# A GRU recurrence with a transformer block behind it, one core: the recurrence's opening loads, first gates and input buffers rearranged

## The chip, the cores and the metric

The kernel runs on one core of a Trainium2 chip. The metric is device time in microseconds from launch to the last store. The kernel before took 3069.19 us (median of 3 runs, 3068.69 to 3070.87).

## What is computed

`x` is [64, 64, 512] (batch, steps, features), `cond_2048` is [64, 512]. A GRU runs over the 64 steps with `cond` as its initial state, and its states are added to `x`; an adaLN transformer block follows, whose six modulation vectors come from the same `cond`. Cut to what matters here:

```
def cell(h, x):
    gi = x @ W_ih + b_ih                      # [64,512] @ [512,1536]
    gh = h @ W_hh + b_hh
    i_r, i_z, i_n = split(gi); h_r, h_z, h_n = split(gh)
    r = sigmoid(i_r + h_r); z = sigmoid(i_z + h_z)
    n = tanh(i_n + r * h_n)
    return (1 - z) * n + z * h
x = x + scan(cell, cond, x over its 64 steps)
shift1, scale1, gate1, shift2, scale2, gate2 = split(cond @ ada_w + ada_b)   # ada_w [512, 3072]
x = x + gate1 * attention(ln(x) * (1 + scale1) + shift1)
x = x + gate2 * ffn(ln(x) * (1 + scale2) + shift2)
```

All is float32.

## The kernel before

The change touches `recurrence` alone; `transformer` comes behind it in a block of its own, and starts when every queue and engine of the recurrence is done.

**Layout.** The 64 batch rows and the 512 features of a state are folded onto 128 partitions: partition `c * 64 + b` holds features `c * 256` to `c * 256 + 255` of batch row `b`. So the state `h`, the gates and the biases are tiles of [128, 256]. `fold(c)` gives the partitions and columns of half `c`, and every transfer between such a tile and memory is written as two, one for each half (64 rows of 1 KB).

**A pair of steps.** Steps are taken two at a time (32 pairs). `x_pair` holds the two steps' inputs, step `e` on partitions `e * 64` to `e * 64 + 63` (64 rows of 2 KB each). TensorE turns it (`turn_x`, into `ps_xT`), ScalarE and VectorE make of it a rounded half and a rest (`xT_hi`, `xT_lo`), and `project_x` multiplies it by `W_ih`, in three products, for both steps at once. `project_h` multiplies the turned state `hT` by `W_hh`, for the gates R, N and Z in that order. VectorE and ScalarE then do the cell, VectorE writes `h`, TensorE turns it (`turn_h`), and GpSimd adds the residual `x_res` into `xh` (`add_res`). The products with `W_ih` for the pair ahead are spread between the steps, so that TensorE has work while the cell is computed.

**SyncE's queue, in order.** The state `cond`, the first `x_pair`, four slices of `W_ih` (128 rows of 6 KB each, into `gru_raw`), four of `W_hh` (into `whh`), the first `x_res`; then, once all of `W_ih` has been split (`s_whi`, `s_wlo`), the six parts of `ada_w` (6 MB in all, over the place of `W_ih`'s raw slices). Then for each step: wait for `xh`, store it, load the `x_res` of the next pair, and on the even step wait for `turn_x` and load the next-but-one `x_pair` (lines 151 to 162).

**ScalarE's queue, in order.** Twelve bias transfers (six tiles by two halves), the first copies, the second pair's `x_pair` (line 247), the four roundings of `W_ih` (line 250), the copies of the first R product, then the biases of `ada_w`: `adab_col`, six transfers that take every 128th number (512 rows of 4 bytes each, line 253), and `adab_gate` (line 256); and only then the first steps' work.

The first step waits for all four slices of `W_hh`, which share the semaphore `s_whh`.

Of the kernel before, what the change touches and what calls it, by code (L numbers as in the profile page):

```python
# [5 lines left out]
ALU = mybir.AluOpType  # L6
# [25 lines left out]
def recurrence(nc, x, cond, w_ih, w_hh, b_ih, b_hh, ada_w, ada_b, res_dram, gate_dram, adaT, ident):  # L32
# [15 lines left out]
    with ctx:  # L48
# [14 lines left out]
        gru_raw = raw[:, 0:KC * G3].rearrange("p (c n) -> p c n", n=G3)  # L63
# [3 lines left out]
        x_pair = sb("x_pair", [P, D])  # L67
# [13 lines left out]

        adab_col = sb("adab_col", [P, 6, KC])
# [11 lines left out]
        s_wraw = [sem(f"s_wraw{c}") for c in range(KC)]  # L94
        s_whh = sem("s_whh")
        s_whi, s_wlo = sem("s_whi"), sem("s_wlo")
        s_bias_in, s_bias, s_h0 = sem("s_bias_in"), sem("s_bias"), sem("s_h0")
        s_xpair, s_xres = sem("s_xpair"), [sem(f"s_xres{d}") for d in range(2)]
# [12 lines left out]
        s_adab, s_condT, s_gate_st = sem("s_adab"), sem("s_condT"), sem("s_gate_st")  # L111

# [16 lines left out]
        def _(sp):  # L129
            def load_res(p, d):  # L130
                for c in range(2):
                    parts, cols = fold(c)
                    sp.dma_start(x_res[d][parts, :], x[:, 2 * p + d, cols]).then_inc(s_xres[d], 16)

            for c in range(2):
                parts, cols = fold(c)
                sp.dma_start(h[1][parts, :], cond[:, cols]).then_inc(s_h0, 16)
            for e in range(2):
                sp.dma_start(x_pair[e * B:(e + 1) * B, :], x[:, e, :]).then_inc(s_xpair, 16)
            for c in range(KC):  # L140
                sp.dma_start(gru_raw[:, c], w_ih[c * P:(c + 1) * P, :]).then_inc(s_wraw[c], 16)
            for c in range(KC):
                sp.dma_start(whh[:, c], w_hh[c * P:(c + 1) * P, :]).then_inc(s_whh, 16)
            for d in range(2):
                load_res(0, d)
            sp.wait_ge(s_whi, KC)
# [4 lines left out]
            for s in range(T):  # L151
                p, d = s // 2, s % 2
                sp.wait_ge(s_xh, s + 1)
                for c in range(2):
                    parts, cols = fold(c)
# [10 lines left out]
            for d in range(2):  # L166
                sp.wait_ge(s_store[d], 32 * PAIRS)
# [3 lines left out]
        def _(pool):  # L171
# [13 lines left out]
            def add_res(s):  # L185
                p, d = s // 2, s % 2
                pool.wait_ge(s_h, s + 1)
                pool.wait_ge(s_xres[d], 32 * (p + 1))
                wait(pool, s_store[d], 32 * p)
# [3 lines left out]
            pool.wait_ge(s_bias_in, 12 * 16)  # L193
# [22 lines left out]
        def _(act):  # L216
            for tile, b, g in ((bias_r, b_ih, R), (bias_r_hh, b_hh, R), (bias_n, b_ih, N), (bias_hn, b_hh, N),
                               (bias_z, b_ih, Z), (bias_z_hh, b_hh, Z)):
                for c in range(2):
# [19 lines left out]

            take_hT(0)  # L240
# [3 lines left out]
            act.wait_ge(s_xtr, 1)  # L244
            take_xT()
            for e in range(2):
                act.dma_start(x_pair[e * B:(e + 1) * B, :], x[:, 2 + e, :]).then_inc(s_xpair, 16)
            for c in range(KC):
                act.wait_ge(s_wraw[c], 16)
                nc.scalar.copy(wih_hi[:, c, :], gru_raw[:, c]).then_inc(s_whi, 1)  # L250
            take_gi(R, 0)
            for i in range(6):
# [27 lines left out]
        def _(dve):  # L280
# [31 lines left out]
            for s in range(T):  # L312
# [30 lines left out]
                if s + 1 < T:  # L343
                    take_hT(s + 1)
# [914 lines left out]
```

## Time and profile before

| | us |
|---|---|
| median of 3 runs | 3069.19 |
| the profiled execution's own time | 3067.07 |
| its span, from the first to the last instruction | 3065.2 |
| TensorE busy | 2994.4 (98%) |
| VectorE, ScalarE, GpSimd busy | 1350.3, 1041.4, 490.7 |

Rows of the timeline give the start and the length of an instruction (merged with like ones, `xN`), its engine, line, and what it writes and reads; SPq and ACTq are the queues of SyncE and ScalarE, and their length is the time that the issue took, not the transfer. `PEclk` is the clock that TensorE was granted, as a share of 2.4 GHz: 0.5 is 1.2 GHz. The DMA share is the mean busy share of the core's 16 DMA engines.

### The profile page before, as it was taken

The page shows a single profiled execution, that of the slowest core. Times are in us where ns is not written, and L with a number is a line of the kernel's source. Part 1 is how long each engine was busy: PE and PEld are TensorE (multiplying, and loading weights), DVE is VectorE, ACT ScalarE, POOL GpSimd, SP SyncE. Part 2 cuts the span into 40 slices and gives each one's busy share as a digit, 9 for nine tenths or more (in the row PEclk, how much of TensorE's full clock was granted, in tenths as well). Part 3 has the DMA queues.
Part 4 walks back from the last instruction along what each step waited for, and adds up shares of the span by engine and source line. Part 5 has one row for each costly group of instructions (what it writes and reads, how often), then busy time and mean ns, then how long its engine had stood idle before and what let it go on. Part 6 is the DMA issues. An engine that isn't in the chain of part 4 may idle for free.

```text
span 3065.2 us, 49220 instructions
## 1 busy us (share of the span) xinstructions
PE 2994.4 (98%) x20496; PEld 2379.3 (78%) x20496; DVE 1350.3 (44%) x2124; ACT 1041.4 (34%) x1808; POOL 490.7 (16%) x681
## 2 busy tenths in 40 slices
PE   6999999995999999999999999999999999999999
PEld 4766667664888888878888888888888878888887
DVE  3443444434334464463345635434464363344633
ACT  3333334333323333342223433323333342333332
POOL 1322222221000121040002202100022040002302
PEclk9999999997999999999999999999999999999999
DMA  6111111114112133141122323211133141122321
GB/s 208 39 39 42 39 42 36 41 30 119 42 46 73 59 101 103 52 138 46 53 65 83 107 83 105 85 46 60 59 96 118 49 132 45 56 63 80 110 76 62
DMA packets 169020, 224.35 MB, mean 73 GB/s; under 512 B 25568, under 2 KB 100192, under 8 KB 168800
## 3 DMA queue, kind: packets, MB, share of 16 engines
q1 hardware_dynamic: 156128, 219.86, 23.1%
q10 hardware_dynamic: 12672, 1.36, 0.4%
q8 instruction: 162, 2.65, 0.4%
q14 instruction: 58, 0.48, 0.1%
HBM read 195.74 MB, written 25.43 MB: 72 GB/s over the span
## 4 chain that ended last, share of the span: by engine, by line
issue 38%; PE 33%; POOL 4%; DMA 2%; DVE 1%; SPq 0%; ACT 0%; POOLq 0%; DVEq 0%; ACTq 0%
PE ps_u L1133 30%; PE ps_pv L1221 1%; PE ps_s L1195 1%; POOL y L932 1%; DMA gt<-gate_dram 1%; POOL y L906 1%; DMA res_dram<-xr 1%; POOL y L935 0%; PE ps_pt L1204 0%; POOL rstd L920 0%; POOL y L909 0%; PE ps_ln L1230 0%; POOL xr L926 0%; DVE wv_lo L1029 0%; POOL veps L916 0%
## 5 line engine op out<-in xcount | busy, mean ns | idle before, releaser
L1133 PE MATMUL ps_u<-xnT_hi,wq_hi 128*128 128x512 f32 x768 | 308.9, 402 | 4.6 <-DVE xnT_lo L1122 4.6
L1133 PE MATMUL ps_u<-xnT_hi,wq_lo 128*128 128x512 f32 x768 | 300.7, 392 | 0.0
L1133 PE MATMUL ps_u<-xnT_lo,wq_hi 128*128 128x512 f32 x768 | 299.9, 390 | 0.0
L906 POOL TENSOR_TENSOR y<-y,gt 128x512 f32<-128x512 f32 x32 | 45.0, 1405 | 1355.1 <-DVE y L1083 1354.0
L1000 ACT CAST at_hi<-ps_pv 128x512 fp32r<-128x512 f32 x128 | 68.7, 589 | 546.9 <-PE ps_pv L1221 546.9
L1083 DVE TENSOR_TENSOR y<-ps_u,y 128x512 f32<-128x512 f32 x192 | 131.8, 688 | 229.7 <-PE ps_u L1133 229.7
L1133 PE MATMUL ps_u<-wo_hi,at_hi 128*128 128x512 f32 x576 | 224.9, 390 | 1.8 <-issue 1.8
L1133 PE MATMUL ps_u<-wo_lo,at_hi 128*128 128x512 f32 x576 | 224.1, 389 | 0.0
L1133 PE MATMUL ps_u<-wo_hi,at_lo 128*128 128x512 f32 x576 | 224.1, 389 | 0.0
L1133 PE MATMUL ps_u<-xnT_hi,wk_hi 128*128 128x512 f32 x512 | 205.9, 402 | 0.0
L1133 PE MATMUL ps_u<-wv_hi,xnT_hi 128*128 128x512 f32 x512 | 203.2, 397 | 1.3 <-DVE wv_lo L1029 1.3
L978 ACT ACTIVATE v<-ps_u,f1b 128x512 f32<-128x512 f32 x128 | 88.2, 689 | 334.5 <-PE ps_u L1133 334.5
L1133 PE MATMUL ps_u<-xnT_hi,wk_lo 128*128 128x512 f32 x512 | 200.5, 392 | 0.0
L1133 PE MATMUL ps_u<-wv_hi,xnT_lo 128*128 128x512 f32 x512 | 199.7, 390 | 0.0
L1133 PE MATMUL ps_u<-xnT_lo,wk_hi 128*128 128x512 f32 x512 | 199.4, 390 | 0.0
L1133 PE MATMUL ps_u<-wv_lo,xnT_hi 128*128 128x512 f32 x512 | 199.2, 389 | 0.0
L1038 DVE TENSOR_TENSOR v<-ps_u,bv 128x512 f32<-128x512 f32 x128 | 87.8, 689 | 204.3 <-PE ps_u L1133 192.7
L1133 PEld LDWEIGHTS ps_u<-xnT_hi,wq_hi 128*128 128x128 f32 x768 | 144.6, 188 | 36.8 <-DVE wk_lo L1029 5.0
L1133 PEld LDWEIGHTS ps_u<-xnT_hi,wq_lo 128*128 128x128 f32 x768 | 144.6, 188 | 31.7
L1133 PEld LDWEIGHTS ps_u<-xnT_lo,wq_hi 128*128 128x128 f32 x768 | 144.9, 189 | 28.2
L962 ACT ACTIVATE kT<-ps_u,qkvb 128x512 f32<-128x512 f32 x128 | 88.1, 688 | 207.9 <-PE ps_u L1133 207.9
L1029 DVE TENSOR_TENSOR wq_lo<-raw,wq_hi 128x1024 fp32r<-128x1024 f32 x64 | 81.5, 1274 | 175.0 <-ACT wq_hi L950 174.9
(172 smaller groups left out, 6343.6 us busy)
## 6 DMA issues: line engine op xcount, KB each, us to landing
raw<-in_L_cond_qkv_w_dram SPq DMA_DIRECT2D x120, 512.0 KB, 3.7
raw<-in_L_cond_ffn_w_dram SPq DMA_DIRECT2D x64, 512.0 KB, 3.6
raw<-in_L_cond_out_w_dram SPq DMA_DIRECT2D x40, 512.0 KB, 3.5
xr<-res_dram SPq DMA_DIRECT2D x64, 256.0 KB, 2.8
x_res<-in_x_dram SPq DMA_DIRECT2D x128, 64.0 KB, 2.3
res_dram<-xh SPq DMA_DIRECT2D x128, 64.0 KB, 2.0
gt<-gate_dram SPq DMA_DIRECT2D x64, 128.0 KB, 3.2
res_dram<-xr SPq DMA_DIRECT2D x32, 256.0 KB, 2.0
```

The lines of the kernel that those rows point to most:

```text
L906: nc.gpsimd.tensor_tensor(y[:, t, :], y[:, t, :], gt[n2 % 2][:], ALU.mult).then_inc(s_gated, 1)
L932: nc.gpsimd.tensor_tensor(y[:, t, :], y[:, t, :], kT[1][:, t % FIN, :], ALU.mult).then_inc(s_end_gated, 1)
L962: nc.scalar.activation((qT, kT)[w][i % 2][:, hd, :], bank(st)[:], ACT.Identity, bias=qkvb[:, w * H + q * HQ + hd:w * H + q * HQ + hd + 1]) ...
L978: nc.scalar.activation(v_sb[n % 2][:], bank(st)[:], ACT.Gelu, bias=bias)
L1000: nc.scalar.copy(to[:, :, s, :], ps_pv[s][:].rearrange("p (x t) -> p x t", t=T)).then_inc(s_at_hi, 1)
L1029: nc.vector.tensor_tensor(dst[1], raw[n % RAW][:].rearrange("p (k n) -> p k n", k=k), dst[0].bitcast(F32), ALU.subtract).then_inc(s_w_lo, 1)
L1038: nc.vector.tensor_tensor(v_sb[t % 2][:], bank(st)[:], bv[:], ALU.add).then_inc(s_dve_took, 1)
L1083: done_y = nc.vector.tensor_tensor(y[:, t, :], bank(st)[:], bias[:] if first else y[:, t, :], ALU.add)
L1133: last = nc.tensor.matmul(bank(st)[:], a(ha, k), w(hw, k), start=(k == 0 and i == 0), stop=(k == KC - 1 and i == 2))
L1195: last = nc.tensor.matmul(ps_s[e * T:(e + 1) * T, col:col + T], q_half[:, 2 * c + e, tok:tok + T], k_half[:, 2 * c + e, tok:tok + T], star ...
L1221: last = nc.tensor.matmul(ps_pv[s][half * T:(half + 1) * T, to], v_sb[i][keys, d:d + T], pT[keys, x:x + T], start=True, stop=True)
```

## The change

Seven edits, all in `recurrence`:

1. Each pair of half transfers becomes one: `folded` views a [64, 512] matrix in memory as (half, batch row, 256 columns) and the transfer goes to all 128 partitions. That holds for the state `cond`, `x_res`, the stores of `xh`, the bias tiles (a broadcast over the batch rows inside the two halves) and, with the step in place of the half, `x_pair`. There is half the number of issues, with twice the bytes.
2. `x_pair` has two buffers, each with its own semaphore. SyncE loads the second pair behind `W_ih` (it was ScalarE), and in the steps waits for `turn_x` one pair earlier.
3. Of the eight weight slices three are under way at a time: the issue of slice `c` waits for slice `c - 3`.
4. Each `W_hh` slice has its own semaphore, and the first step's gates are computed slice by slice (`first_gates`): for slice `k` the products of R, N and Z, then slice `k + 1`.
5. `adab_col` is no longer loaded by six transfers of 4-byte rows: `adab_rows` loads `ada_b` as 24 rows of 128 numbers, TensorE turns it once behind step 1's gates into `ps_gate_n`, and VectorE copies it out.
6. `adab_gate` goes from ScalarE's queue to SyncE's, ahead of `ada_w`.
7. The first `x_pair` is loaded and turned ahead of the state.

```
-            for c in range(2):
-                parts, cols = fold(c)
-                sp.dma_start(h[1][parts, :], cond[:, cols]).then_inc(s_h0, 16)
-            for e in range(2):
-                sp.dma_start(x_pair[e * B:(e + 1) * B, :], x[:, e, :]).then_inc(s_xpair, 16)
-            for c in range(KC):
-                sp.dma_start(gru_raw[:, c], w_ih[c * P:(c + 1) * P, :]).then_inc(s_wraw[c], 16)
-            for c in range(KC):
-                sp.dma_start(whh[:, c], w_hh[c * P:(c + 1) * P, :]).then_inc(s_whh, 16)
+            def folded(rows):
+                return rows.rearrange("b (c n) -> c b n", c=2)
+
+            def load_res(p, d):
+                sp.dma_start(x_res[d][:], folded(x[:, 2 * p + d, :])).then_inc(s_xres[d], 16)
+
+            def load_pair(p):
+                sp.dma_start(x_pair[p % 2][:], x[:, 2 * p:2 * p + 2, :].rearrange("b e n -> e b n"))\
+                    .then_inc(s_xpair[p % 2], 16)
+
+            load_pair(0)
+            sp.dma_start(h[1][:], folded(cond)).then_inc(s_h0, 16)
+
+            for c in range(2 * KC):
+                if c >= 3:
+                    sp.wait_ge((s_wraw + s_whh)[c - 3], 16)
+                if c == KC:
+                    load_pair(1)
+                k = c % KC
+                to, w, s = (gru_raw, w_ih, s_wraw) if c < KC else (whh, w_hh, s_whh)
+                sp.dma_start(to[:, k], w[k * P:(k + 1) * P, :]).then_inc(s[k], 16)
+            sp.dma_start(adab_rows[:], ada_b.rearrange("(r p) -> r p", p=P)).then_inc(s_rows, 16)
             for d in range(2):
                 load_res(0, d)
...
                 sp.wait_ge(s_xh, s + 1)
-                for c in range(2):
-                    parts, cols = fold(c)
-                    sp.dma_start(res_dram[:, s, cols], xh[d][parts, :]).then_inc(s_store[d], 16)
+                sp.dma_start(folded(res_dram[:, s, :]), xh[d][:]).then_inc(s_store[d], 16)
                 if p + 1 < PAIRS:
                     load_res(p + 1, d)
                 if d == 0 and p + 2 < PAIRS:
-                    sp.wait_ge(s_xtr, p + 2)
-                    for e in range(2):
-                        sp.dma_start(x_pair[e * B:(e + 1) * B, :], x[:, 2 * (p + 2) + e, :]).then_inc(s_xpair, 16)
+                    sp.wait_ge(s_xtr, p + 1)
+                    load_pair(p + 2)
...
-                for c in range(2):
-                    first = COL[g] + c * HD
-                    act.dma_start(tile[fold(c)[0], :], b[first:first + HD].partition_broadcast(B))\
-                        .then_inc(s_bias_in, 16)
+                halves = b[COL[g]:COL[g] + D].rearrange("(c n) -> c n", c=2).unsqueeze(1).broadcast_to([2, B, HD])
+                act.dma_start(tile[:], halves).then_inc(s_bias_in, 16)
...
+            def first_gates():
+
+                pe.wait_ge(s_hT[0], 1)
+                pe.wait_ge(s_hT[1], 1)
+                pe.wait_ge(s_condT, 2)
+                for k in range(KC):
+                    pe.wait_ge(s_whh[k], 16)
+                    for g in (R, N, Z):
+                        last = project_slice(g, k)
+                        if k == KC - 1:
+                            last.then_inc(s_gate, 1)
...
+                if s == 1:
+                    pe.wait_ge(s_hn, 2)
+                    pe.wait_ge(s_rows, 16)
+                    nc.tensor.transpose(ps_gate[N][:, 0:6 * KC], adab_rows[:], ident[0:6 * KC, 0:6 * KC])\
+                        .then_inc(s_rowsT, 1)
```

How the instructions stand on SyncE's queue, in its steps. Before (the destination's shape stands behind the names; `x2` is two issues):

```order
L156 DMA res_dram<-xh0 64x256 [waits s_xh]
L156 DMA res_dram<-xh0 64x256
L133 DMA x_res0<-in_x_dram 64x256 x2
L162 DMA x_pair<-in_x_dram 64x512 [waits s_xtr]
L162 DMA x_pair<-in_x_dram 64x512
L156 DMA res_dram<-xh1 64x256 [waits s_xh]
```

and now, with the opening ahead of it (weights, and the second pair's input between them):

```order
L138 DMA x_pair0<-in_x_dram 128x1x512
L142 DMA h1<-in_cond_2048_dram 128x1x256
L151 DMA raw<-in_L0_cond_W_ih_dram 128x1536 x3
L151 DMA raw<-in_L0_cond_W_ih_dram 128x1536 [waits s_wraw0]
L138 DMA x_pair1<-in_x_dram 128x1x512 [waits s_wraw1]
L151 DMA whh<-in_L0_cond_W_hh_dram 128x1536
...
L166 DMA res_dram<-xh0 2x64x256 [waits s_xh]
L135 DMA x_res0<-in_x_dram 128x1x256
L138 DMA x_pair0<-in_x_dram 128x1x512 [waits s_xtr]
L166 DMA res_dram<-xh1 2x64x256 [waits s_xh]
```

An even step's six issues became three, and the side of a transfer that lies in memory now begins with a count of 2, as the stores' `2x64x256` shows (a load's row shows the tile's side; its memory side is 2x64x256 or 2x64x512 in the same way).

TensorE, the first step's gates. Before:

```order
L360 MATMUL ps_xT<-ident,x_pair 128x128 [waits s_xpair,s_xT_lo,s_whh,s_condT]
L360 MATMUL ps_xT<-ident,x_pair 128x128 x3
L378 MATMUL ps_gate_r<-whh,hT 64x256 [waits s_hT0]
L378 MATMUL ps_gate_r<-whh,hT 64x256 x3
L378 MATMUL ps_gate_r<-whh,hT 64x256 [waits s_hT1]
L378 MATMUL ps_gate_r<-whh,hT 64x256 x3
L378 MATMUL ps_gate_n<-whh,hT 64x256 x8
L378 MATMUL ps_gate_z<-whh,hT 64x256 x8
```

and now:

```order
L362 MATMUL ps_xT<-ident,x_pair1 128x128 [waits s_xpair1,s_xT_lo]
L362 MATMUL ps_xT<-ident,x_pair1 128x128 x3
L377 MATMUL ps_gate_r<-whh,hT 64x256 [waits s_condT,s_whh0,s_hT1,s_hT0]
L377 MATMUL ps_gate_r<-whh,hT 64x256
L377 MATMUL ps_gate_n<-whh,hT 64x256 x2
L377 MATMUL ps_gate_z<-whh,hT 64x256 x2
L377 MATMUL ps_gate_r<-whh,hT 64x256 [waits s_whh1]
```

The turn no longer waits for `W_hh`, and each slice has six products behind its own wait; gate R is complete only with the last slice.

## Rows read from the trace of the kernel before

**Rows 1.** Busy time by stretch: opening, first step, the other steps.

```profile
core 0: us, PE busy (x) PEld busy (x) DVE busy (x) ACT busy (x) POOL busy (x), PEclk, DMA share, GB/s
0.00:28.20 28.20, 11.97 (x42) 8.99 (x42) 8.51 (x8) 9.72 (x13) 2.14 (x8) 1.00 0.90 303
28.20:48.20 20.00, 13.06 (x65) 8.43 (x65) 3.81 (x9) 5.95 (x13) 1.46 (x2) 0.74 0.98 302
48.20:703.00 654.80, 652.16 (x4518) 455.97 (x4518) 260.85 (x603) 240.59 (x654) 184.98 (x252) 1.00 0.14 39
```

**Rows 2.** Timeline of the first 60 us: start us, us, engine, line, operation.

```profile
9.30 1.28 ACT L226 ACT_TABLE_LOAD   x1 [9.30 <-issue]
12.09 2.84 ACT L250 CAST wih_hi<-raw 128x1536 fp32r<-128x1536 f32 x2 [0.28 <-issue]
26.01 9.58 ACTq L253 DMA_DIRECT2D adab_col<-in_L_cond_ada_b_dram  x3
28.85 3.00 PE L378 MATMUL ps_gate_r<-whh,hT 128*64 128x256 f32 x16
31.62 2.58 PE L378 MATMUL ps_gate_n<-whh,hT 128*64 128x256 f32 x16
34.04 1.90 PE L378 MATMUL ps_gate_z<-whh,hT 128*64 128x256 f32 x16
40.11 0.58 ACT L229 CAST xT_hi<-ps_xT 128x512 fp32r<-128x512 f32 x1 [14.16 <-issue]
41.33 0.41 DVE L320 TENSOR_TENSOR ar<-ps_gate_r,gi_r 128x256 f32<-128x256 f32 x1
42.11 1.28 ACT L269 ACT_TABLE_LOAD   x1
48.16 0.33 PE L356 MATMUL ps_hT<-ident,h 128*128 128x128 f32 x1 [1.27 <-DVE h L342]
59.73 0.60 PE L360 MATMUL ps_xT<-ident,x_pair 128*128 128x128 f32 x4
```

**Rows 3.** The same view: the third issue of `adab_col`.

```profile
25.45 0.53 ACTq L253 DMA_DIRECT2D adab_col<-in_L_cond_ada_b_dram  x1
```

**Rows 4.** Instructions of tile `whh`, first 30 us: issue to landing of its four slices.

```profile
L143 SPq DMA_DIRECT2D whh<-in_L_cond_W_hh_dram x4: 438/658/817, 6.1 to 8.3; - x4
DMA to landing us min/median/max: 14.2/16.9/19.9
```

**Rows 5.** Busy time by stretch, columns as in rows 1: `ada_w` alone, then a store, two `x_res`, an `x_pair`.

```profile
30.00:40.00 10.00, 5.93 (x42) 3.41 (x38) 0.00 (x0) 0.00 (x0) 0.00 (x0) 0.84 1.10 350
403.50:404.00 0.50, 0.50 (x4) 0.37 (x3) 0.00 (x0) 0.00 (x0) 0.00 (x0) 1.00 0.55 131
405.00:405.50 0.50, 0.50 (x10) 0.29 (x6) 0.20 (x1) 0.50 (x2) 0.00 (x0) 1.00 0.42 121
418.50:419.00 0.50, 0.50 (x8) 0.35 (x6) 0.40 (x2) 0.00 (x0) 0.00 (x0) 1.00 0.50 184
```

**Rows 6.** Timeline of one pair of steps in the recurrence's middle.

```profile
402.43 1.11 SPq L156 DMA_DIRECT2D res_dram<-xh  x2
404.05 0.60 PE L360 MATMUL ps_xT<-ident,x_pair 128*128 128x128 f32 x4
413.53 1.11 SPq L156 DMA_DIRECT2D res_dram<-xh  x2
424.33 0.60 PE L360 MATMUL ps_xT<-ident,x_pair 128*128 128x128 f32 x4
```

**Rows 7.** Busy time by stretch: idle TensorE, its clock behind, the end of `ada_w`.

```profile
26.00:28.00 2.00, 0.00 (x0) 0.00 (x0) 0.00 (x0) 0.00 (x0) 1.44 (x2) 1.00 1.07 287
30.00:32.00 2.00, 2.00 (x12) 1.14 (x10) 0.00 (x0) 0.00 (x0) 0.00 (x0) 0.50 1.11 349
...
44.00:46.00 2.00, 2.00 (x6) 1.52 (x6) 0.70 (x2) 1.73 (x5) 0.51 (x1) 0.50 0.96 223
```

**Rows 8.** DMA issues from 300 to 400 us: count, KB each, median us from issue to landing.

```profile
x_pair<-in_x_dram SPq DMA_DIRECT2D x10, 128.0 KB, 2.7
```

More of the change, by code:

```diff
@@ L66, in recurrence @@
             sb(n, [P, HD]) for n in ("bias_r", "bias_z", "bias_r_hh", "bias_z_hh", "bias_n", "bias_hn"))
-        x_pair = sb("x_pair", [P, D])
+        x_pair = [sb(f"x_pair{i}", [P, D]) for i in range(2)]
         xT_hi = sb("xT_hi", [P, KC, P], F32R)
@@ L93, in recurrence @@
         s_id0, s_ident = sem("s_id0"), sem("s_ident")
[L94 to L95 removed]
+        s_wraw, s_whh = ([sem(f"s_{n}{c}") for c in range(KC)] for n in ("wraw", "whh"))
         s_whi, s_wlo = sem("s_whi"), sem("s_wlo")
         s_bias_in, s_bias, s_h0 = sem("s_bias_in"), sem("s_bias"), sem("s_h0")
[L98 removed]
+        s_xpair, s_xres = ([sem(f"s_{n}{i}") for i in range(2)] for n in ("xpair", "xres"))
         s_xtr, s_xT_hi, s_xT_lo = sem("s_xtr"), sem("s_xT_hi"), sem("s_xT_lo")
@@ L243, in _ @@
                 nc.scalar.copy(condT_v[:, i], ps_hT[i]).then_inc(s_condT, 1)
[L244 to L250, printed above, removed]
-            take_gi(R, 0)
-            for i in range(6):
-                act.dma_start(adab_col[:, i, :], ada_b[i * D:(i + 1) * D].rearrange("(k p) -> p k", p=P),
-                              allow_slow_non_contiguous=True).then_inc(s_adab, 16)
-            for i in range(2):
-                act.dma_start(adab_gate[i * B:(i + 1) * B, :],
-                              ada_b[(2 + 3 * i) * D:(3 + 3 * i) * D].partition_broadcast(B)).then_inc(s_adab, 16)
+            for k in range(KC):
+                act.wait_ge(s_wraw[k], 16)
+                nc.scalar.copy(wih_hi[:, k, :], gru_raw[:, k]).then_inc(s_whi, 1)
+            take_gi(R, 0)
             for s in range(T):
@@ L356, in turn_h, with turn_x @@
                     nc.tensor.transpose(to[:, 0:P], h[d][:, i * P:(i + 1) * P], ident[:]).then_inc(s_htr, 1)
-            def turn_x():
+            def turn_x(p):
+                pe.wait_ge(s_xpair[p % 2], 16 * (p // 2 + 1))
                 for k in range(KC):
-                    last = nc.tensor.transpose(ps_xT[:, k * P:(k + 1) * P], x_pair[:, k * P:(k + 1) * P], ident[:])
+                    last = nc.tensor.transpose(ps_xT[:, k * P:(k + 1) * P], x_pair[p % 2][:, k * P:(k + 1) * P], ident[:])
                 last.then_inc(s_xtr, 1)
@@ L369, in project_x, with project_slice @@
                     last.then_inc(s_gi_mm, 1)
+            def project_slice(g, k):
+                for c in range(2):
+                    first = COL[g] + c * HD
+                    last = nc.tensor.matmul(ps_gate[g][fold(c)[0], 0:HD], hT[:, k, :], whh[:, k, first:first + HD],
+                                            start=(k == 0), stop=(k == KC - 1))
+                return last
             def project_h(g, s):
@@ L375, in project_h @@
                         pe.wait_ge(s_hT[k], s + 1)
-                    for c in range(2):
-                        first = COL[g] + c * HD
-                        last = nc.tensor.matmul(ps_gate[g][fold(c)[0], 0:HD], hT[:, k, :], whh[:, k, first:first + HD],
-                                                start=(k == 0), stop=(k == 3))
+                    if g == N and k == 0 and s == 2:
+                        pe.wait_ge(s_cols, 1)
+                    last = project_slice(g, k)
                 last.then_inc(s_gate, 1)
+            def first_gates():
+                pe.wait_ge(s_hT[0], 1)
+                pe.wait_ge(s_hT[1], 1)
+                pe.wait_ge(s_condT, 2)
+                for k in range(KC):
+                    pe.wait_ge(s_whh[k], 16)
+                    for g in (R, N, Z):
+                        last = project_slice(g, k)
+                        if k == KC - 1:
+                            last.then_inc(s_gate, 1)
             def project_cond(i):
@@ L396, in _ @@
             pe.wait_ge(s_ident, 1)
-            pe.wait_ge(s_h0, 32)
+            turn_x(0)
+            pe.wait_ge(s_h0, 16)
             turn_h(1)
-            pe.wait_ge(s_xpair, 32)
-            turn_x()
             pe.wait_ge(s_xT_hi, 1)
@@ L405, in _ @@
                 pe.wait_ge(s_wlo, k + 1)
-                for g in range(3):
+                for g in (R, N, Z):
                     project_x(g, [k])
-            pe.wait_ge(s_condT, 2)
-            pe.wait_ge(s_whh, 16 * KC)
             for s in range(T):
```

49 lines of the change are left out of this document (29 added, 20 removed).

## The prediction

> **What bounds the kernel now.** I read the busy time by stretch first [rows 1]. From 48.2 us on TensorE is busy for 652.16 of the recurrence's 654.80 us at full clock, and no part of the transformer is touched, so nothing is to be had there, but anything that makes TensorE wait is paid in full. The DMA engines are at 0.14 of their time in the steps: plenty for 16 engines. The opening is different. In the first 28.2 us the DMA engines are at 0.90 and TensorE is busy for 11.97 us; in the next 20 us TensorE is busy for 13.06 at a mean clock of 0.74.
>
> The timeline [rows 2] shows what it waits for. `W_hh`'s last slice is issued at 8.3 us and lands 19.9 us later, at 28.2 [rows 4]; the gates follow at 28.85. Then ScalarE, whose queue holds the issues of `adab_col` and `adab_gate`, is stuck in them until 40.0 and rounds the second pair's `xT_hi` only at 40.11. So the first state is turned at 48.16, and the third pair's input at 59.73. From there the rhythm is fixed: 20.28 us a pair (404.05 to 424.33) [rows 6]. I measure the change by when that turn at 59.73 comes, and by the 29 pairs behind it whose input is still loaded in the steps.
>
> **The change, part by part.** Taken by its waits alone the opening gains. Six bias issues in place of twelve free ScalarE some 4 us earlier than 9.30 [rows 2]; six issues of `adab_col` and two of `adab_gate` leave its queue, so `xT_hi` no longer waits from 26 to 40; the table load at 42.11 gets cover; first gates slice by slice cost TensorE the same 48 records and need no idle time at the last slice. The turn of `ada_b` and its copy are two small instructions behind step 1's gates and I cost them at nothing: the input's wait below hides them, and without it they are under 0.3 us, the length of a `turn_h` matmul. The limit of three slices costs nothing while two slices (1.6 MB, 4.5 us at 350 GB/s [rows 5]) are still queued when the next is issued. SyncE's fewer issues free no one: TensorE waits for none of them in the steps.
>
> What decides is how the merged transfers are carried. Every transfer of the kernel before begins, on both sides, with a count of 64 or 128, and a store of 64 rows moves 131 GB/s in a half-microsecond window [rows 5]. With a DMA share of 0.55 that is 131 / (0.55 x 16) = 14.9 GB/s a busy engine, so some nine engines at once. The merged ones have a count of 2 at the head of their memory side. I take it that a transfer is dealt out over the engines by its outermost count: 64 or 128 go over 16 engines, 2 over two. The trace of before has no such transfer, so this is an assumption that its rows neither carry nor exclude; I give it the larger chance because the memory side is the only thing that both lists of the order show as new. The Trainium skill (DMA: Bandwidth & Descriptors, "Why a DMA increments its semaphore by 16 and not by 1") has it so: the number of engines is the largest up to 16 that divides the slowest non-1 count of both sides, which is 2 here, and they are the lowest-numbered ones. No run shown here tests that.
>
> What an engine moves, from [rows 5]: 14.9 GB/s in the store's window, 121 / (0.42 x 16) = 18.0 in `x_res`'s, 184 / (0.50 x 16) = 23.0 in the best of `x_pair`'s, 350 / 16 = 21.9 in `ada_w`'s long train. Short bursts of four rows hold much start-up, long trains little, so I take 23 and keep 18 for the range and 14.9 for a rival.
>
> *Opening.* On each of the two engines lie: `x_pair` 131 KB, `cond` 65.5, eight slices of 49.2, the second `x_pair` 131, together 721 KB; on ScalarE's queue six biases of 65.5, 393 KB in 384 rows. ScalarE's issues are held too: an issue of `adab_col` has 512 rows, 32 an engine; the third takes 0.53 us, the fourth to sixth together 9.58 [rows 2, 3], about 3 us for 32 rows. 3 us / 32 is 94 ns a row, the time of one 2 KB row of `ada_w` at 21.9 GB/s. So a queue holds some 100 to 128 rows an engine, and the engine takes rows from both queues in turn. The skill's same page ("Queues, rings and completion order") says round robin between queues; the trace agrees with its 94 ns. Of 384 bias rows about 256 must have gone before ScalarE is free. SyncE's rows up to `W_hh`'s last slice are 64 + 64 (`x_pair`, `cond`) + 64 (eight slices) + 64 (`x_pair`), 256 as well. So both come at about the same time: (721 + 262) KB / 23 GB/s + 2 us = 44.7 us. ScalarE then has its table load, three copies and `xT_hi`, and four roundings of 1.42 ahead, some 8.5 us; behind them TensorE has the last slice's nine products, the turn and the gates, some 9; and from `ar` to the turn of the state it took 6.83 us (41.33 to 48.16), of which the table load, now covered, held 1.6. That is about 67 in place of 48.16.
>
> The queue runs on meanwhile: the rest of the biases 131 KB, `x_res` 131, `adab_gate` 16, `ada_w` 393 an engine, 671 KB or 29.2 us, to 73.9. Behind it stand the first store, `x_res` and the third `x_pair`, 262 KB or 11.4 us: it lands at 85.3. That is later than the 67 + 11.57 = 78.6 at which TensorE asks, so it sets the end: 85.3 - 59.73 = **26 us lost**. This holds even if ScalarE is not held, since the bytes are the same.
>
> *Steps.* The even step's store is issued at 413.53 and the next turn of `x` comes at 424.33: 10.80 us [rows 6]. In them the two engines must move the store 65.5 KB, `x_res` 65.5 and `x_pair` 131 each: 262 KB, 11.4 us at 23 GB/s, with 1.1 us ahead (issue at 402.43, first traffic at about 403.5) and 0.2 behind: 12.7. So TensorE stands 1.9 us a pair. The second buffer of `x_pair` doesn't help, since the load is still issued behind the store. The bounds: at 18 GB/s the stop is 14.6 + 1.3 - 10.8 = 5.1 us; above 27 GB/s, which no row shows, it is 0. The odd step's 131 KB fit into the rest of the pair. TensorE's clock: a stop at 26 to 28 us was followed by 0.50 at 30 to 32 [rows 7], and the gates R and N then took 3.00 and 2.58 us where Z at full clock took 1.90 [rows 2]: 1.8 us more. I take half of that, 0.9, since this stop is a little shorter. Sum 2.8 x 29 = **81 us**.
>
> Together 26 + 81 = 107: the profiled execution's 3067.07 becomes 3174, and the median of the runs stands 2.12 us above it: 3176, given as **3175**.
>
> **The rivals.**
>
> *The count of 2 doesn't matter, all 16 engines carry a merged transfer (faster).* For it: 16 engines are used by everything seen so far. The skill's same page ("Rules for kernel authors") advises just this edit, one 128-partition transfer for two halves. Then rounding starts some 2 us earlier, TensorE's opening products end at 23.5, gates at 29, and with `xT_hi` and the table load out of the way the first state is turned at about 34. The third `x_pair` is due at 34 + 11.6 = 45.6 but stands behind `ada_w`, whose transfer ended at about 46 before (223 GB/s at 44 to 46 us [rows 7]) and has the same bytes ahead of it now: about 46.8. Gain 59.7 - 46.8 = 13 us: 3056.
>
> *Two engines, but the step's train is on time.* It decides if an engine does over 27 GB/s, or if the store's write and the loads overlap. Only the opening is paid: 3069 + 26 = 3095.
>
> *Two engines, which become the bound.* A pair needs 393 KB of each; at the store's 14.9 GB/s that is 26.4 us for 20.28: 6.1 x 29 = 177, and the opening's 1916 KB take 131 us, 71 more: 3317. Against it: the low rate comes from a burst on many engines at once.
>
> *The edits cancel out:* a few engines, or the opening alone on fewer, with 13 won and about as much lost: within 6 us of 3069.
>
> **How the numbers follow.** The forecast has 0.62, all 16 engines 0.17, on time 0.09, the bound 0.08, cancelling out 0.04. The predicted time is the forecast's, 3175. Its own range is 3125 (stop without loss of clock, a shorter opening) to 3265 (18 GB/s throughout: 5.1 x 29 = 148, opening 49). The given range goes from 3085, which takes in the second rival, to 3265; it leaves out the faster case and the bound. A change of 0.2%, 6 us, is what a measurement here can tell from none: faster 0.17, same 0.03, slower 0.80.
>
> **What would show it.** The turn of the third pair at about 85 us. In the steps a period of 22 to 24 us instead of 20.28, TensorE idle for 2 to 4 us ahead of `turn_x`, released by the DMA of `x_pair`; that load's time to landing at 9 to 13 us instead of 2.7 [rows 8]; DMA share unchanged at 0.14 but spread evenly over the pair, at some 40 to 46 GB/s whenever it is busy, never 131. ScalarE's bias issues ending near 40 us rather than 9.3. It is wrong if `x_pair` lands within 3 us of its issue: then the first rival holds, and the third turn comes at 47. It is wrong in its size if TensorE's stop is there and its clock stays at 1.00, or if the engines do another rate than 23 GB/s.

## The result and the profile after

| | before | changed |
|---|---|---|
| median of the runs, us | 3069.17 (3068.69 to 3070.87, 4 runs) | 3202.73 (3199.91 to 3206.41, 4 runs) |
| profiled execution: time, span, us | 3067.07, 3065.2 | 3199.91, 3198.1 |
| ratio to before | | 1.0435 (95%: 1.0417 to 1.0453) |

The change makes the kernel 133.6 us slower. 3175 was forecast, with 3085 to 3265 as the range.

The chain of waits is of no help here: 63% of it is "issue", time for which the profile shows no releaser. The busy time by stretch shows the places (columns as in rows 1):

```profile
core 0: us, PE busy (x) PEld busy (x) DVE busy (x) ACT busy (x) POOL busy (x), PEclk, DMA share, GB/s
0.00:28.00 28.00, 1.78 (x6) 1.01 (x6) 0.00 (x0) 0.00 (x0) 0.71 (x6) 1.00 0.53 167
28.00:48.00 20.00, 3.10 (x7) 2.48 (x8) 5.89 (x5) 8.06 (x9) 0.00 (x0) 1.00 0.47 153
...
90.00:838.00 748.00, 670.23 (x4416) 456.18 (x4412) 255.68 (x591) 235.48 (x640) 180.26 (x248) 0.96 0.10 33
838.00:3198.00 2360.00, 2316.66 (x15872) 1905.55 (x15872) 1079.97 (x1504) 784.99 (x1128) 302.99 (x416) 0.99 0.25 78
```

Two stretches are to be held against [rows 1]. In the first 28 us TensorE has 1.78 us of work where it had 11.97, and the DMA engines are at 0.53 and 167 GB/s where they were at 0.90 and 303. In the steps TensorE has 670.23 us of 748.00, where it had 652.16 of 654.80, and its mean clock is 0.96, not 1.00. The transformer's part, from 838, takes 2360 us; before it took 3065.2 - 703 = 2362 [rows 1]. Nothing came from there.

The opening, in rows of the timeline (start us, us, engine or queue, line, operation):

```profile
2.46 5.29 ACTq L229 DMA_DIRECT2D bias_n<-in_L_cond_b_ih_dram  x1
7.78 6.11 ACTq L229 DMA_DIRECT2D bias_hn<-in_L_cond_b_hh_dram  x1
12.28 1.09 PE L362 MATMUL ps_xT<-ident,x_pair 128*128 128x128 f32 x4 [12.28 <-DMA x_pair<-in_x_dram]
13.92 13.18 ACTq L229 DMA_DIRECT2D bias_z<-in_L_cond_b_ih_dram  x1
27.13 11.33 ACTq L229 DMA_DIRECT2D bias_z_hh<-in_L_cond_b_hh_dram  x1
38.49 1.28 ACT L236 ACT_TABLE_LOAD   x1 [38.49 <-issue]
41.49 5.60 ACT L255 CAST wih_hi<-raw 128x1536 fp32r<-128x1536 f32 x4
49.85 13.16 SPq L161 DMA_DIRECT2D raw<-in_L_cond_ada_w_dram  x6
56.06 0.60 PE L362 MATMUL ps_xT<-ident,x_pair 128*128 128x128 f32 x4
66.42 0.33 PE L357 MATMUL ps_hT<-ident,h 128*128 128x128 f32 x1 [1.44 <-DVE h L339]
85.17 1.09 PE L362 MATMUL ps_xT<-ident,x_pair 128*128 128x128 f32 x4 [6.86 <-DMA x_pair<-in_x_dram]
```

The first input lands at 12.28 us. ScalarE's six bias issues, some half a microsecond each when nothing is in the way, take until 38.46: four of them are held for 5 to 13 us. So rounding starts at 41.49 instead of 12.09 [rows 2], the first state is turned at 66.42 instead of 48.16, and the third pair's input at 85.17, 6.86 us after TensorE was ready, instead of at 59.73: 25.4 us lost.

In the steps, the view of waits from 100 to 800 us names one wait (us in total, times, longest; the kernel before has none for `x_pair` there):

```profile
PE ps_xT L362 <- DMA x_pair<-in_x_dram: 71.9, 29, 2.8
```

That is 71.9 / 29 = 2.48 us a pair. From 85.17 to the last such turn at 778.85 there are 29 pairs, 23.92 us each. Before, 28 pairs from 80.0 to 647.1 give a mean of 20.25 (the pair of [rows 6] has 20.28). So 3.67 us are lost a pair, 106.4 in all. With the opening's 25.4 it is 131.8 of the 132.8 us between the two profiled executions. A stop of 2.48 doesn't make 3.67. Four turns in a row, and the clock around three of them:

```profile
396.65 0.63 PE L362 MATMUL ps_xT<-ident,x_pair 128*128 128x128 f32 x4 [2.48 <-DMA x_pair<-in_x_dram]
405.64 0.52 SPq L166 DMA_DIRECT2D res_dram<-xh  x1
419.55 0.99 PE L362 MATMUL ps_xT<-ident,x_pair 128*128 128x128 f32 x4 [2.45 <-DMA x_pair<-in_x_dram]
444.06 1.09 PE L362 MATMUL ps_xT<-ident,x_pair 128*128 128x128 f32 x4 [2.43 <-DMA x_pair<-in_x_dram]
468.33 0.63 PE L362 MATMUL ps_xT<-ident,x_pair 128*128 128x128 f32 x4 [2.47 <-DMA x_pair<-in_x_dram]
```

```profile
397.00:399.00 2.00, 2.00 (x21) 1.25 (x21) 0.69 (x1) 1.65 (x5) 0.00 (x0) 1.00 0.14 49
...
420.00:422.00 2.00, 2.00 (x11) 1.10 (x11) 0.69 (x1) 1.39 (x4) 0.00 (x0) 0.50 0.14 48
...
445.00:447.00 2.00, 2.00 (x11) 1.17 (x12) 0.69 (x1) 1.78 (x5) 0.00 (x0) 0.51 0.14 48
...
469.00:471.00 2.00, 2.00 (x20) 1.35 (x22) 0.81 (x2) 1.94 (x5) 0.00 (x0) 1.00 0.14 48
```

The distances of the turns are 22.90, 24.51 and 24.27 us, and this pattern runs through the steps: TensorE always stops for some 2.45 us, and behind two stops of three it works at 1.2 GHz (0.50) for a while, which makes that pair 1.5 us longer. The turn's own row tells the same: 0.63 us long at full clock, about 1.0 at half.

What the DMA engines do from 405 to 420 us, in the DMA view (GB/s in 40 slices of 0.375 us), and TensorE in one of these microseconds:

```profile
GB/s 0 0 0 0 11 25 38 14 14 30 8 14 25 49 93 46 46 49 49 49 49 46 49 49 55 49 49 55 49 49 55 49 49 55 49 55 49 46 49 49
```

```profile
417.00:418.00 1.00, 0.10 (x1) 0.00 (x0) 0.00 (x0) 0.00 (x0) 0.00 (x0) 1.00 0.13 51
```

A share of 0.13 of 16 engines is 2.1 engines: two are busy and fourteen are not used, and TensorE is idle while they work. The even store is issued at 405.64; its traffic begins in the fifth slice, at 406.5, and is slow until about 410.5, the twelfth to fifteenth slice: 131 KB in some 4.0 us, 16.4 GB/s an engine. From there the two loads go at 49 to 50 GB/s, 25 an engine: 393 KB in 7.9 us, to 418.4. `turn_x` starts at 419.55, so some 1.1 us lie between the last bytes by these rates and the landing.

The slow start doesn't belong to stores as such. The odd step's store, issued at 415.33 while the loads are under way, and the `x_res` behind it go at the loads' rate. In the kernel with a count of 16 (below) the odd store, issued at 415.93, finds the engines idle, and is slow as well. The even store and the odd one here, and the odd one there with what follows it:

```profile
407.00:410.00 3.00, 3.00 (x29) 1.96 (x30) 0.42 (x1) 0.78 (x2) 0.96 (x2) 1.00 0.13 22
419.00:424.00 5.00, 4.45 (x26) 2.71 (x28) 0.95 (x2) 1.95 (x5) 0.73 (x1) 0.66 0.14 48
```

```profile
417.50:420.00 2.50, 2.50 (x23) 1.70 (x23) 0.69 (x1) 1.78 (x5) 0.00 (x0) 1.00 0.12 20
420.00:423.00 3.00, 3.00 (x32) 1.98 (x28) 1.42 (x4) 2.05 (x6) 1.12 (x2) 1.00 0.14 48
```

So it is a store at the head of an idle queue that is slow, with the two engines counted as busy all the while. Why is not shown.

### The profile page after: what moved, and what is told of

Its sections match the earlier page's. It is cut to its first block, busy times and chain, and to the rows that moved or that the text cites. A ratio compares the mean times of both kernels' runs of the same rounds, so it can differ in the third digit from the quotient of the medians.

```text
span 3198.1 us, 49049 instructions
## 1 busy us (share of the span) xinstructions
PE 3025.5 (95%) x20497; PEld 2388.7 (75%) x20497; DVE 1353.1 (42%) x2125; ACT 1041.3 (33%) x1808; POOL 492.0 (15%) x681
## 4 chain that ended last, share of the span: by engine, by line
issue 63%; POOL 7%; DMA 2%; PE 1%; SPq 0%; POOLq 0%; DVE 0%; ACT 0%; DVEq 0%; ACTq 0%
POOL y L956 2%; POOL y L930 1%; PE ps_u L1157 1%; POOL y L933 1%; DMA gt<-gate_dram 1%; POOL xr L950 1%; DMA res_dram<-xr 1%; POOL rstd L944 1%; POOL y L959 1%; POOL veps L940 0%; POOL shift_by L947 0%; POOL less_mean L941 0%; SPq L846 0%; DMA xr<-res_dram 0%; DMA kT<-gate_dram 0%
```

## The experiments

In each the third pair's turn of `x` (59.73 us before, 85.17 in the changed kernel) tells what the opening costs, and the distance of the turns what the steps do. With L for the third turn and P for the mean distance from it to the last, 3069.2 + (L - 59.73) + 29 x (P - 20.25) should give the time:

| kernel | L, us | P, us | by L and P | measured median | ratio to before (95%) |
|---|---|---|---|---|---|
| changed | 85.17 | 23.92 | 3201 | 3202.73 | 1.0435 (1.0417 to 1.0453) |
| all transfers in halves | 49.91 | 20.25 | 3059 | 3058.46 | 0.9966 (0.9953 to 0.9979) |
| before, steps merged | 62.32 | 23.96 | 3179 | 3178.87 | 1.0357 (1.0342 to 1.0372) |
| before, biases merged | 79.41 | 20.25 | 3089 | 3088.20 | 1.0063 (1.0048 to 1.0078) |
| `x_pair` in halves | 73.95 | 20.26 | 3084 | 3082.93 | 1.0043 (1.0026 to 1.0060) |
| `x_pair` issued first | 81.62 | 20.31 | 3093 | 3093.09 | 1.0076 (1.0061 to 1.0091) |
| stop filled with work | 86.57 | 22.93 | 3174 | 3172.33 | 1.0337 (1.0319 to 1.0354) |
| halves, no limit | 50.07 | 20.26 | 3060 | 3059.99 | 0.9967 (0.9956 to 0.9979) |
| halves, third load early | 48.12 | 20.25 | 3058 | 3057.17 | 0.9961 (0.9946 to 0.9976) |
| `x_pair` with a count of 4 | 79.78 | 20.61 | 3100 | 3100.53 | 1.0100 (1.0086 to 1.0113) |
| `x_pair` with a count of 16 | 73.21 | 20.25 | 3083 | 3081.82 | 1.0040 (1.0026 to 1.0054) |
| halves, late biases | 50.20 | 20.25 | 3060 | 3059.72 | 0.9969 (0.9957 to 0.9981) |
| the same, no limit | 49.35 | 20.26 | 3059 | 3058.40 | 0.9964 (0.9952 to 0.9977) |

The two numbers leave no kernel unexplained by more than 2 us, so what each edit did in these two places is all that it did.

**All transfers in halves.** Every merged transfer of the changed kernel is two again, everything else stays. Of the edit one of five such places:

```diff
-                sp.dma_start(x_res[d][:], folded(x[:, 2 * p + d, :])).then_inc(s_xres[d], 16)
+                for c in range(2):
+                    parts, cols = fold(c)
+                    sp.dma_start(x_res[d][parts, :], x[:, 2 * p + d, cols]).then_inc(s_xres[d], 16)
```

> Theory (only the merged transfers lose, because each is carried by two DMA engines): with every one of them in halves again, and all other edits kept, no load or store is carried by two engines, x_pair lands some 3 us after its issue, the period of a pair is 20.28 us again, and the opening shows what the other edits are worth: about 3056, 13 us under the kernel before. Rival (the other edits cost: the limit of three slices, the second input buffer, the turned bias columns): the time stays near 3200, or at least well above 3069.

3058.46: the merged transfers are the whole loss, 144 us, and the other edits together gain 10.9 (6 to 14 by the interval). The forecast's rival with 16 engines had put that at 13. What it says of the opening is there too: TensorE is fed early, and the third input stands behind `ada_w`.

```profile
25.47 0.60 PE L370 MATMUL ps_xT<-ident,x_pair 128*128 128x128 f32 x4
25.99 0.65 PE L385 MATMUL ps_gate_r<-whh,hT 128*64 128x256 f32 x4
35.82 0.33 PE L365 MATMUL ps_hT<-ident,h 128*128 128x128 f32 x1 [1.47 <-DVE h L347]
49.91 0.63 PE L370 MATMUL ps_xT<-ident,x_pair 128*128 128x128 f32 x4 [2.20 <-DMA x_pair<-in_x_dram]
```

**Only the steps' transfers merged, in the kernel before.** The three edits of the steps (store, `x_res`, `x_pair`) in the old kernel with its single `x_pair`:

```diff
-                for c in range(2):
-                    parts, cols = fold(c)
-                    sp.dma_start(res_dram[:, s, cols], xh[d][parts, :]).then_inc(s_store[d], 16)
+                sp.dma_start(folded(res_dram[:, s, :]), xh[d][:]).then_inc(s_store[d], 16)
...
-                    for e in range(2):
-                        sp.dma_start(x_pair[e * B:(e + 1) * B, :], x[:, 2 * (p + 2) + e, :]).then_inc(s_xpair, 16)
+                    sp.dma_start(x_pair[:], x[:, 2 * (p + 2):2 * (p + 2) + 2, :].rearrange("b e n -> e b n"))\
+                        .then_inc(s_xpair, 16)
```

> The kernel before with the transfers of the steps alone merged (store, x_res, x_pair from the third pair on). Theory: the whole loss of the steps comes back, with one input buffer as with two: a period of 23.9 us, 3.63 x 29 = 105 us, and 0 to 6 us in the opening for the first x_res: 3174 to 3180. Rival (part of the steps' loss comes from the second buffer's order of issue or from other edits): under 3150.

3178.87, with 23.96 us a pair. The steps' loss is whole here, so the second input buffer neither causes it nor, in this order of issues, helps against it.

**Only the biases merged, in the kernel before.**

```diff
-                for c in range(2):
-                    first = COL[g] + c * HD
-                    act.dma_start(tile[fold(c)[0], :], b[first:first + HD].partition_broadcast(B))\
-                        .then_inc(s_bias_in, 16)
+                halves = b[COL[g]:COL[g] + D].rearrange("(c n) -> c n", c=2).unsqueeze(1).broadcast_to([2, B, HD])
+                act.dma_start(tile[:], halves).then_inc(s_bias_in, 16)
```

> The kernel before with the six biases' loads alone merged. Theory: a period of 20.28 us in the steps, and an opening that is longer, since two engines have 393 KB more each to carry ahead of and between the weight slices (17 us at 23 GB/s), and ScalarE is held in its bias issues and in adab_col's behind them: W_hh's last slice at 34 to 45 us in place of 28.2, and the whole 10 to 20 us slower, 3080 to 3090. Rival (the bias loads hide beside the weights): 3069 within 3.

3088.20, 18.8 us slower, at 20.25 us a pair. Six loads that only the opening has cost this much, and ScalarE doesn't leave their issues before 30.00:

```profile
3.43 12.12 ACTq L220 DMA_DIRECT2D bias_hn<-in_L_cond_b_hh_dram  x1
15.58 10.96 ACTq L220 DMA_DIRECT2D bias_z<-in_L_cond_b_ih_dram  x1
26.57 3.43 ACTq L220 DMA_DIRECT2D bias_z_hh<-in_L_cond_b_hh_dram  x1
33.35 5.59 ACT L248 CAST wih_hi<-raw 128x1536 fp32r<-128x1536 f32 x4 [0.80 <-issue]
```

One step of the expectation did not come. `W_hh`'s last slice was to land at 34 to 45 us, but it is issued by 7.7, and the longest time to landing of the four slices is 20.2 us, so it has landed by 27.9, as before. What is late are the four roundings: they start at 33.35 instead of 12.09 [rows 2], and everything behind them moves.

**`x_pair` alone in halves, in the changed kernel.**

```diff
-                sp.dma_start(x_pair[p % 2][:], x[:, 2 * p:2 * p + 2, :].rearrange("b e n -> e b n"))\
-                    .then_inc(s_xpair[p % 2], 16)
+                for e in range(2):
+                    sp.dma_start(x_pair[p % 2][e * B:(e + 1) * B, :], x[:, 2 * p + e, :]).then_inc(s_xpair[p % 2], 16)
```

> The changed kernel with x_pair alone in halves. Theory (what two engines have to carry between the even store's issue and the next turn of x decides): store 3.9 us, x_res 2.7, the halves under 1 us and 1.3 of start-up and end are 8.9 us, under the 10.80 that are there, so TensorE doesn't stop and its clock stays at 1.00 in the steps: period 20.28; the opening keeps 12 to 20 us of its loss: 3080 to 3090. Rival (the stop needs only one merged transfer ahead of x_pair's): a stop of 1 us or more a pair and over 3110.

3082.93. The store and `x_res` are still carried by two engines, and `x_pair` waits for them there: from its issue to landing it takes a median of 5.6 us in the steps, not 2.7 [rows 8]. That is in time, so the stop is gone, and with it the fall of the clock.

**`x_pair`'s load issued ahead of the even step's store.** The same transfers on the same two engines, in another order:

```diff
+                if d == 0 and p + 2 < PAIRS:
+                    sp.wait_ge(s_xtr, p + 1)
+                    load_pair(p + 2)
                 sp.wait_ge(s_xh, s + 1)
                 sp.dma_start(folded(res_dram[:, s, :]), xh[d][:]).then_inc(s_store[d], 16)
                 if p + 1 < PAIRS:
                     load_res(p + 1, d)
-                if d == 0 and p + 2 < PAIRS:
-                    sp.wait_ge(s_xtr, p + 1)
-                    load_pair(p + 2)
```

> The changed kernel with the same merged transfers, but x_pair's load issued half a pair earlier, ahead of the even step's store and x_res, which the second buffer allows. Theory (the stop is a matter of the queue's order on two engines, not of their throughput): of 20.28 us a pair they are busy 2 x 3.9 + 2 x 2.7 + 5.1 = 18.3, x_pair has over 15 us to land, and the stop and the fall of the clock vanish: 3.6 x 29 = 105 us less, and some 6 of the opening, since the third x_pair no longer stands behind the first store: 3092 (3085 to 3100). Rival (two engines at 18.3 of 20.28 us are too full: the store or x_res becomes late instead, VectorE or POOL wait for them): a period of over 21 us, above 3115.

3093.09, at 20.31 us a pair. Instructions of `x_pair` from 100 to 800 us:

```profile
L362 PE MATMUL ps_xT<-ident,x_pair x116: 271/272/273, 103.6 to 671.0; 128*128 128x128 f32 x116
L138 SPq DMA_DIRECT2D x_pair<-in_x_dram x28: 544/846/963, 103.1 to 650.0; - x28
```

No turn is longer than 273 ns a matmul, so the clock had not fallen at any of them, and no wait for the load is listed. Two engines suffice for a pair's 393 KB each; the 110 us depended on the place of one issue in a queue. The expectation says that the second buffer allows this place, but the rows don't bear that out. With a single buffer the load has to wait only for the turn that empties it, and that comes well ahead of the even store: at 404.05 for 413.53 in the kernel before [rows 6], and here at 407.41 for 416.36, half a microsecond behind the place where the load is issued now (406.95). By these times one buffer would do too; it was not tried.

**The stop filled with work.** 16 transposes of the identity, whose result is overwritten, stand where TensorE stops:

```diff
                 if d == 0 and not last:
                     pe.wait_ge(s_xT_lo, p + 1)
+                    if p:
+                        for _ in range(16):
+                            nc.tensor.transpose(ps_xT[:, 0:P], ident[:], ident[:])
                     turn_x(p + 1)
```

> The changed kernel with 16 transposes of the identity matrix (about 2.2 us) in the place where TensorE stops for x_pair in each pair; they compute nothing that is used. Theory (of the 3.63 us lost a pair 2.48 are the stop and 1.15 the fall of TensorE's clock behind it): the stop stays, filled, the clock stays at 1.00 and the period falls from 23.91 to 22.8: 3203 - 1.15 x 29 = 3170. Rival (the longer gates behind the stop have another cause, such as the late xT): 3200 or above.

3172.33, 30.4 us less with more work. The clock stays at 1.00 behind the load:

```profile
405.90 1.91 PE L435 MATMUL ps_xT<-ident 128*128 128x128 f32 x16
408.40 0.66 PE L362 MATMUL ps_xT<-ident,x_pair 128*128 128x128 f32 x4 [0.59 <-DMA x_pair<-in_x_dram]
408.99 1.95 PE L377 MATMUL ps_gate_r<-whh,hT 128*64 128x256 f32 x16
```

```profile
408.00:410.00 2.00, 1.60 (x14) 1.15 (x16) 0.29 (x1) 0.89 (x3) 0.00 (x0) 1.00 0.14 48
410.00:412.00 2.00, 2.00 (x22) 1.34 (x20) 0.83 (x2) 1.59 (x5) 0.73 (x1) 1.00 0.14 48
```

So of the 3.67 us a pair, 22.93 - 20.25 = 2.68 are the late load and 23.92 - 22.93 = 0.99 the clock (by the measured times, with the third turn 1.4 us later in this kernel, (30.4 + 1.4) / 29 = 1.10).

**`x_pair` as one transfer with another count.** Neither splitting nor moving a transfer tells if its count of 2 is at fault or the merging. These two loads are one transfer of the same 128 rows of 2 KB, with 4 and with 16 at the head:

```diff
-                sp.dma_start(x_pair[p % 2][:], x[:, 2 * p:2 * p + 2, :].rearrange("b e n -> e b n"))\
+                s = min(2 * p, T - 4)
+                sp.dma_start(x_pair[p % 2][:], x[0:32, s:s + 4, :].rearrange("b e n -> e b n"))\
                     .then_inc(s_xpair[p % 2], 16)
```

> The changed kernel with x_pair's load still one transfer of 128 rows of 2 KB, but with a count of 4 at the head of its memory side: 32 batch rows of 4 neighbouring steps in place of 64 of 2, so the kernel projects the wrong rows of x; bytes, rows and everything else are the same. Theory (the outermost count is the number of engines): four engines carry 65.5 KB each, 2.6 us instead of 5.1, at about 98 GB/s together; the load lands about 10.5 us after the even store's issue, the stop all but vanishes, and the opening's three loads take 8 us less: 3085 to 3097. Rival (one transfer is carried by two engines because two halves were put into one, whatever its counts): 3203 as the changed kernel.

> The same with a count of 16: 8 batch rows of 16 neighbouring steps, again the wrong rows of x. Theory: all 16 engines carry it, as they do the two halves, so the time is that of the changed kernel with x_pair alone in halves, 3083, within 4 us. Rival (as for the count of 4): 3203.

3100.53 and 3081.82. With a count of 4 the load goes at 99 GB/s at a DMA share of 0.27, which is 4.3 engines; the windows ahead of and behind it, with a store and an `x_res` on two engines, have 0.14 and 49:

```profile
402.00:403.00 1.00, 1.00 (x12) 0.68 (x10) 0.18 (x1) 0.00 (x0) 0.00 (x0) 1.00 0.27 99
403.00:404.00 1.00, 1.00 (x12) 0.67 (x10) 0.79 (x3) 0.00 (x0) 0.00 (x0) 1.00 0.27 99
404.00:405.00 1.00, 1.00 (x8) 0.53 (x5) 0.76 (x3) 0.42 (x1) 0.00 (x0) 1.00 0.14 49
```

The loss shrinks to 20.61 - 20.25 = 0.36 us a pair with 4, 10 us in all, where the expectation had next to none; the time lies 3.5 us above the expected range. With 16 the load passes in a burst, and the time is that of the two halves, within 1.1 us:

```profile
409.50:410.00 0.50, 0.50 (x8) 0.36 (x6) 0.30 (x1) 0.00 (x0) 0.00 (x0) 1.00 0.79 270
```

In these loads, whose other side is 128 partitions, the count at the head of the memory side is the number of engines: 2 and 4 by the DMA share, 16 by the time and by a share that two or four engines can't reach. No load with another count was tried. This is what the Trainium skill states (DMA: Bandwidth & Descriptors, "Why a DMA increments its semaphore by 16 and not by 1"), and the runs agree. The Trainium skill's advice on the same page ("Rules for kernel authors") to put two halves into one 128-partition transfer cost 144 us here, and here the measurement decides.

**The limit of three slices.** The kernel with halves, without the wait:

```diff
             for c in range(2 * KC):
-                if c >= 3:
-                    sp.wait_ge((s_wraw + s_whh)[c - 3], 16)
                 if c == KC:
```

> The kernel with all transfers in halves again, without the limit of three weight slices under way. Theory (prediction: the limit costs nothing): 3058, within 3 us, W_hh's last slice at 29.6 us as with the limit, and the third x_pair still behind ada_w at 49.9. Rival (the limit leaves the queue empty for a while): W_hh's last slice at about 28, and up to 2 us faster.

3059.99 beside 3058.46, and the intervals overlap: the limit costs nothing that this measurement could tell. In the changed kernel it was not taken out, but there the DMA share is nowhere under 0.12 in the stretches of 2 us from 4 to 84 us, so the two engines hardly stood idle for want of an issue.

**The third pair's load ahead of `ada_w`**, in the kernel with halves:

```diff
+            sp.wait_ge(s_xtr, 1)
+            load_pair(2)
             sp.wait_ge(s_whi, KC)
             sp.wait_ge(s_wlo, KC)
```

> The kernel with all transfers in halves again, with the third pair's load issued ahead of ada_w's instead of behind the first store. Theory (what is left of the opening's loss there is the stop of 2.20 us for that load behind ada_w, as in the forecast's rival of 16 engines): the third turn of x comes at 47.7 in place of 49.91, the clock stays at 1.00 behind it (some 1 us more): 3055. Rival: ada_w's later end or another wait takes its place: 3058.

The third turn comes at 48.12, no longer waiting, and the median is the lowest of all, 3057.17. But it is only 1.3 us below that with halves alone, and their intervals overlap. The turn follows the first state's by 11.7 us here, without the 2.20 us of waiting, but that state is turned at 36.39, 0.6 us later than with halves alone. The expected 47.7 was missed by 0.4 us and the expected 3055 by 2.2, of which the later turn explains only the 0.4.

**The biases' loads behind ScalarE's roundings**, in the kernel just described, and the same without the limit:

```diff
                 nc.scalar.copy(wih_hi[:, k, :], gru_raw[:, k]).then_inc(s_whi, 1)
+            for i in range(6):
+                load_bias(i)
```

> All transfers in halves, the third x_pair ahead of ada_w, and the twelve bias loads issued by ScalarE behind its four roundings instead of at the start. Theory (in the opening the third and fourth slice of W_ih are late because the biases' 0.8 MB, 2.3 us at 350 GB/s, are carried ahead of them, and ScalarE starts rounding at 12.4 only since it issues them first): rounding starts at about 7.5, TensorE's opening products end 2 to 3 us earlier, the third turn of x comes at about 46 in place of 48.1: 3054 to 3056, the fastest version. Rival (the same bytes ahead of W_hh's last slice keep the gates where they are, or the biases' landing at 26 us becomes the wait): 3057 or more.

> The same without the limit of three slices. Theory (the limit costs nothing): as with it, within 2 us. Rival (with the biases out of the way the limit leaves the queue short): 1 to 2 us faster.

3059.72 and 3058.40: the rival holds, with its second reason, that the biases' landing becomes the wait. Rounding starts at 7.87 and the second pair's input is turned at 21.32 instead of 26.04, 4.7 us earlier. But the biases now land behind `x_res` and the head of `ada_w`:

```profile
31.29 0.43 DVE L322 TENSOR_TENSOR bias_r<-bias_r,bias_r_hh 128x256 f32<-128x256 f32 x1 [12.28 <-DMA bias_z_hh<-in_L_cond_b_hh_dram]
32.97 0.42 DVE L331 TENSOR_TENSOR ar<-ps_gate_r,gi_r 128x256 f32<-128x256 f32 x1 [0.32 <-POOL gi_r L200]
```

VectorE stands 12.28 us for `bias_z_hh`, `ar` comes at 32.97 where it was at 31.16, and all that had been won is lost again. Without the limit the third turn comes 0.85 us earlier and the median is 1.3 us lower, as the rival had it, but the intervals overlap, and in the kernel with halves the median without it was 1.5 us higher. So what the limit is worth is under 2 us, and its sign is open.

## Why the prediction was right, and by how much its terms were off

*Cause and direction.* That the merged transfers are carried by two engines was an assumption at 0.62, which no row of before carried. The DMA share of 0.13 with 51 GB/s bears it out, and the count of 4 and of 16 show that it is the outermost count. The two places of the loss are the ones forecast.

*The opening, 26 us forecast, 25.4 measured.* The third turn came at 85.17 for 85.3, set by the queue's bytes as the forecast had it. Ways inside were off, and cancelled: ScalarE was free at 38.5, not 44.7, but from there to the first state's turn 27.9 us passed, not 22.3, since the nine products of the last slice were not all that was left. All of TensorE's opening products stood behind the roundings, from 44.90 until the second input's turn at 56.06. So the state was turned at 66.42 for 67, and neither mattered for the end. The 23 GB/s an engine were a little low for loads (25). The experiments part the sum in another way: the other edits win 9.8 us (59.73 to 49.91), and the merged transfers take 35.3 (49.91 to 85.17), of them 11.2 by `x_pair` (73.95 with it in halves). 13 and 39 were forecast.

*The steps, 81 us forecast, 106.4 measured.* This is the term that was mis-sized. The clock was put at 0.9 us a pair, half of 1.8, and is 0.99: it fell after two stops of three, at 1.5 us each; 3 us in all. The stop was put at 1.9 us a pair and is 2.68 in the filled kernel: 23 us. Of its parts the store takes 4.0 us and not 65.5 / 23 = 2.85, the loads 7.9 and not 8.55, the start-up 0.9 and not 1.1, the end 1.1 and not 0.2. Together 13.9 us from the store's issue to the turn, for 12.7. Against that stand not 10.80 us [rows 6] but 11.3, as the kernel with a count of 16 shows, which has the same issues and no stop (406.24 to 417.55); 13.9 - 11.3 = 2.6. So one rate for the whole train was the fault: the store at its head found the engines idle and went at 16.4 GB/s an engine, while the odd store, behind the loads, kept their rate. A row for such a store was there, 14.9 GB/s [rows 5], and was set aside as that of a burst on many engines.

*What was costed at nothing.* The limit of three slices: right within 2 us, by its removal from the kernels with halves. The turned bias column: its two instructions take 0.24 and 0.17 us, and no wait names them. The second input buffer: right, by the steps merged with a single one. The forecast's reason is right too, that the load is still issued behind the store: with the load moved ahead, all of the steps' loss but 0.06 us a pair is gone. That this needs the second buffer is not shown.

*The rivals.* All 16 engines, 3056: not what the change did, but the halves made it come true at 3058.46, with the third input behind `ada_w` as described. The step's train on time, 3095: not so, but nearly with the count of 4 (3100.53) and within 2 us with the load first (3093.09). The two engines as the bound, 3317: no; in each pair they are idle for a while, and with the load issued first the period is 20.31. The edits cancelling out: no.

*The signs that were named.* Period 22 to 24 us (23.92), TensorE idle 2 to 4 us (2.48), landing at 9 to 13 us (issued at 406.76, turned at 419.55: 12.8), bias issues until near 40 (38.46), never 131 GB/s: all there. Two were off: together they did 49 to 51 GB/s in loads and mostly 8 to 38 in the store, not 40 to 46 whenever busy; and the DMA share in the steps fell to 0.10 instead of staying at 0.14, with 33 GB/s where it was 39. By 33 / (0.10 x 16) an engine moves 20.6 GB/s of busy time, before 39 / (0.14 x 16) = 17.4: fewer engines, each less busy for the same bytes.

## What to carry to other kernels

Before two transfers are merged into one, read the counts at the head of both sides: in these runs the count of 2, 4 or 16 there decided how many of the 16 DMA engines carry it, and the profile shows two engines as a DMA share of 0.13 with a steady 49 to 51 GB/s. A transfer on few engines does not only come late itself: whatever is issued behind it waits on those engines (`x_pair`'s halves took 5.6 us instead of 2.7), and an engine whose own queue holds such issues stands in them, here ScalarE for 38 us. And if a load is late by little, look first at where it is issued: a place ahead of the store was worth 110 us with the same transfers, against 144 for giving them all engines.

## What the runs showed of the hardware beyond that

- On two engines the loads go at 25 GB/s each. A store of 128 rows of 1 KB goes at about 16.4 GB/s each where it finds them idle (20 to 22 GB/s together over most of it), and at the loads' rate where it is issued behind them (48 GB/s together from 419 to 424 us; 51 from 70 to 84, with the first store behind `ada_w`).
- Stops of 2.43 to 2.48 us in every pair, some 20 us of full work between them: TensorE's granted clock went to 0.50 after two stops of three, with pair lengths of 22.9, 24.5 and 24.3 us in turn in most of the steps. With 1.91 us of each stop filled it never fell. Why one stop of three is spared was not tried.
- Of ScalarE's six merged bias issues the first two took 1.15 and 0.52 us, the next four 5.29 to 13.18. That a full queue on the two engines holds them is inferred from this, not shown.
